# Audio tower block: a third recency product per head group on GpSimd, deviation moved, copies and router products reordered

**Profile.** The page is one execution under the profiler, slowest core; times in us unless marked ns, Lnnn a source line. Parts: engine busy times, 40 slices in busy tenths (PEclk is TensorE's granted clock), DMA queues, the critical chain, the costliest instruction groups (busy, mean ns, idle before and its releaser), DMA issues.

```text
span 1011.6 us, 28353 instructions
## 1 busy us (share of the span) xinstructions
PE 973.5 (96%) x9344; PEld 780.9 (77%) x9344; DVE 862.7 (85%) x1886; ACT 738.0 (73%) x1838; POOL 430.4 (43%) x710
## 2 busy tenths in 40 slices
PE   3799999999999999999999999899999999999997
PEld 2577777777777777777777766688888888888886
DVE  5789889889889989989989886588889888888886
ACT  2378787877887878787778766777777767777775
POOL 4356666576576576675675554209500000000000
PEclk8599999999999999999999999999999999999999
DMA  2322322322322323323223210111111111111111
GB/s 54 98 61 74 94 70 73 93 71 74 89 74 73 93 72 79 88 74 91 74 75 86 71 52 24 37 42 45 49 45 50 48 47 45 50 48 47 51 44 41
DMA packets 115002, 64.96 MB, mean 64 GB/s; under 512 B 74637, under 2 KB 113813, under 8 KB 114865
## 3 DMA queue, kind: packets, MB, share of 16 engines
q1 hardware_dynamic: 114145, 62.94, 23.0%
q10 hardware_dynamic: 720, 0.20, 0.1%
HBM read 15.36 MB, written 16.38 MB: 31 GB/s over the span
## 4 chain that ended last, share of the span: by engine, by line
PE 82%; DVE 10%; issue 3%; ACT 2%; DMA 2%; SPq 1%; ACTq 0%; DVEq 0%
PE ps_o L1342 11%; PE ps_st L1317 10%; PE ps_s L1290 9%; PE ps_st L1529 8%; PE ps_qk L1545 8%; PE ps_s L1529 8%; PE ps_in L1545 8%; DVE mx L916 5%; PE ps_tail L1556 2%; PE ps_st L1325 2%; PE ps_tail L1376 2%; PE ps_qk L1242 2%; PE ps_tail L1355 2%; PE ps_o L1399 1%; PE ps_tail L1372 1%
## 5 line engine op out<-in xcount | busy, mean ns | idle before, releaser
L700 ACT ACTIVATE pt<-ps_st 125x500 f32<-125x500 f32 x512 | 307.0, 601 | 134.0 <-PE ps_st L1325 124.8
L916 DVE TENSOR_REDUCE mx<-ps_s 125x2 f32<-125x500 f32 x512 | 336.2, 667 | 29.7 <-PE ps_s L1290 29.6
L1290 PE MATMUL ps_s<-stacks 96*125 96x250 bf16 x1024 | 201.3, 279 | 7.6 <-DVE mx L916 5.7
L1317 PE MATMUL ps_st<-stacks 100*125 100x250 bf16 x1024 | 204.0, 281 | 0.5 <-issue 0.5
L595 POOL TENSOR_TENSOR pt<-pt,factor 125x250 f32<-125x250 f32 x256 | 173.8, 692 | 50.7 <-ACT pt L700 49.9
L1136 DVE TENSOR_TENSOR stacks<-stacks 128x1000 bf16<-128x1000 f32 x128 | 154.0, 1203 | 4.4
L1290 PEld LDWEIGHTS ps_s<-stacks 96*125 96x125 bf16 x1024 | 123.2, 140 | 27.8 <-issue 13.0
L1317 PEld LDWEIGHTS ps_st<-stacks 100*125 100x125 bf16 x1024 | 117.3, 138 | 29.4 <-ACT pt L700 19.6
L1342 PE MATMUL ps_o<-pt,v_sb 125*17 125x250 f32 x2048 | 134.8, 381 | 0.0
L770 ACT ACTIVATE stacks<-ps_st,b_sel 128x250 f32<-128x250 f32 x256 | 99.3, 472 | 38.6 <-PE ps_st L1529 38.6
L1134 DVE CAST stacks<-stacks 128x1000 bf16<-128x1000 f32 x128 | 87.0, 679 | 43.3 <-PE ps_qk L1545 24.5
(11 more groups left out here) (211 smaller groups left out, 1646.2 us busy)
## 6 DMA issues: line engine op xcount, KB each, us to landing
stacks<-parts SPq DMA_DIRECT2D x384, 62.5 KB, 2.6
h_rows<-h_all SPq DMA_DIRECT2D x64, 125.0 KB
stacks<-h_rows SPq DMA_DIRECT2D x64, 125.0 KB
out_h<-stacks SPq DMA_DIRECT2D x64, 125.0 KB
wf<-in_w SPq DMA_DIRECT2D x16, 256.0 KB, 3.5
xq_rows<-xq SPq DMA_DIRECT2D x48, 62.5 KB
xe_rows<-xe SPq DMA_DIRECT2D x48, 62.5 KB, 2.3
x_raw<-in_x SPq DMA_DIRECT2D x16, 125.0 KB, 3.1
```

The source lines that it names most:

```text
L700: act.activation(pt[0:P, h, :, :].rearrange("p a t -> p (a t)"), ps_st[h % 2][0:P, 0:NT * T], ACT.Exp, scale=LAMBDA).then_inc(s_exp, 1)
L916: dve.tensor_reduce(mx[0:P, row.u % 2, h * NT:(h + 1) * NT], ps_s[h % 2][0:P, 0:NT * T].rearrange("p (a t) -> p a t", a=NT), AX_X, ALU.max ...
L1290: last = pe.matmul(ps_s[h % 2][0:P, t * T:(t + 1) * T], head(0, row, h, ROWS_MAX, t * P, P), head(1, row, h, ROWS_MAX, 0, T), start=True, ...
L1317: last = pe.matmul(ps_st[h % 2][0:P, t * T:(t + 1) * T], head(1, row, h, ROWS_ALL, t * P, P), head(0, row, h, ROWS_ALL, 0, T), start=(t == ...
```

**Old kernel.**

| what | value |
|---|---|
| time, median of 3 runs (lowest to highest) | 1010.98 us (1010.74 to 1011.02) |
| the profiled execution | 1013.42 us, its span 1011.6 us |
| busy over the span | PE 96%, DVE 85%, ACT 73%, POOL 43% |
| busy from 200 to 300 us | PE 99.58, DVE 90.17, ACT 80.64, POOL 65.08 us |
| chain that ended last, by engine | PE 82%, DVE 10%, issue 3%, ACT 2% |
| granted TensorE clock, 100 to 560 us | 1.00 |
| DVE L928 and L929, the terms of the second norm, mean of one | 169 and 530 ns |
| POOL L556, the last step of `deviation`, mean of one | 197 ns |
| POOL L571, high part of a weight piece, mean of one | 613 ns |
| POOL L548 and L550, `parts_of_x`, mean of one | 604 and 664 ns |

**Reference program.**

```python
h = tok(x)                                            # differences, two moving averages, linear
q, k, v = layernorm(h) @ w_qkv.T                      # 8 heads, 16 wide
attn = q @ k.T / 4
bias = where(pos <= 0, pos * log(0.9), 0)             # pos = key - query
h = h + softmax(attn + bias) @ v @ w_out.T + b_out
z = layernorm(h)
aw = softmax(z @ attn_w + attn_b, over tokens)
gates = softmax(sum(z * aw) @ gate_w + gate_b)        # top 2 of 8 experts per row
h = h + sum over the 2 of g * gelu(gelu(z @ w1[e] + b1[e]) @ w2[e] + b2[e])
```

**Change tried.** Three of four heads (0, 1, 2, 4, 5, 6) take the recency factor by GpSimd, and TensorE's `diag` matmul is left for heads 3 and 7. The two small operations that end the second norm's statistics go from VectorE to the front of GpSimd's `deviation`. The router's three products for each half row become two, by putting both halves of the weights side by side, and VectorE adds the terms. The turned outputs, the copies of ScalarE behind them and several once-a-group operations change their step.

```diff
-BY_POOL = 2
+BY_POOL = 3

 # gpsimd
 def deviation(row):
+    pool.wait_ge(s_ag2, row.count(NT))
+    if row.after(1):
+        pool.wait_ge(s_xn2, row.plus(-1).count(NT))
+    pool.tensor_scalar(ve2[0:P, 0, :], mv2[0:P, :, 1], EPS, None, ALU.add).then_inc(s_ve2, 1)
+    pool.tensor_scalar(ve2[0:P, 1, :], mv2[0:P, :, 0], -1.0, None, ALU.mult).then_inc(s_ve2, 1)
     pool.wait_ge(s_ve2, row.count(2))
...
-if h == 1 and begins_group(ahead) and ahead.group > 0:
+if h == 2 and begins_group(ahead) and ahead.group > 0:
     deviation_of_inputs(ahead.group)
-if h == 2 and begins_group(here) and here.group > 0:
+if h == 3 and begins_group(here) and here.group > 0:
     normed_low(here.group)
     parts_of_x(here.group)

 # scalar
-if h == 1 and begins_group(here) and here.group > 0:
+if h == 2 and begins_group(here) and here.group > 0:
     normed_high(here.group)
-if h == 5 and begins_group(ahead) and ahead.group > 0:
+if h == 6 and begins_group(ahead) and ahead.group > 0:
     rstd_wide(ahead.group)
-if h == 6 and old.exists:
+if h == 5 and i.exists:
+    o_out(i, 0)
+if h == 5 and old.exists:
     o_turned_out(old)
-if h == 6 and i.exists:
-    o_out(i, 0)
-if h == 6 and done.exists:
+if h == 5 and done.exists:
     norm2_hi(done)

 # vector
-    dve.tensor_scalar(ve[0:P, 0, :], mv[0:P, :, 1], EPS, None, ALU.add).then_inc(s_var, 1)
-    dve.tensor_scalar(ve[0:P, 1, :], mv[0:P, :, 0], -1.0, None, ALU.mult).then_inc(s_var, 1)
...
 def router_out(row):
-    dve.tensor_copy(sg_all[0:P, row.index, :, :].rearrange("p t e -> p (t e)"),
-                    ps_o[0:P, 0:NT * (1 + E)]).then_inc(s_sgo, 1)
+    terms = ps_o[0:P, 0:2 * NT * (1 + E)].rearrange("p (t a e) -> p t a e", t=NT, a=2)
+    dve.tensor_reduce(sg_all[0:P, row.index, :, :], terms.rearrange("p t a e -> p t e a"), AX_X,
+                      ALU.add).then_inc(s_sgo, 1)
...
+if h == 0 and begins_group(here) and here.group > 0:
+    normed_inputs(here.group)
-if h == 7 and begins:
-    normed_inputs(ahead.group)

 # tensor
 for t in range(NT):
-    dst = ps_o[0:P, t * (1 + E):(t + 1) * (1 + E)]
-    for n, (part, w) in enumerate(((0, wrh), (0, wrl), (1, wrh))):
-        last = pe.matmul(dst, xt_all[:, row.index, part, t * P:(t + 1) * P], w[:],
-                         start=(n == 0), stop=(n == 2))
+    dst = ps_o[0:P, 2 * t * (1 + E):2 * (t + 1) * (1 + E)]
+    of = xt_all[:, row.index, :, t * P:(t + 1) * P]
+    pe.matmul(dst, of[:, 0, :], wr[:].rearrange("p a e -> p (a e)"), start=True, stop=False,
+              skip_group_check=True)
+    last = pe.matmul(dst[:, 0:1 + E], of[:, 1, :], wrh, start=False, stop=True, skip_group_check=True)
...
+if h == 5 and old.exists:
+    turn_o(old)
 if h == 5 and done.exists:
     turn_norm2(done)
-if h == 6 and old.exists:
-    turn_o(old)
-if h == 6 and begins:
+if h == 7 and begins:
     turn_rstd(ahead.group, nxt if nxt.exists else None)
 if h == 7 and old.exists:
     project(old)
```

More of the change, by code:

```diff
@@ L220, in phases @@
         wrf = sb("wrf", [D, 1 + E])
-        wrh = sb("wrh", [D, 1 + E], BF16)
-        wrl = sb("wrl", [D, 1 + E], BF16)
+        wr = sb("wr", [D, 2, 1 + E], BF16)
+        wrh, wrl = wr[:, 0, :], wr[:, 1, :]
         power = sb("power", [D, NT * U])
@@ L907, in _ @@
             dve.wait_ge(s_wo, 16 * 3)
-            dve.tensor_copy(wrh[:], wrf[:]).then_inc(s_wr, 1)
+            dve.tensor_copy(wrh, wrf[:]).then_inc(s_wr, 1)
             dve.wait_ge(s_wr, 1)
-            dve.tensor_tensor(wrl[:], wrf[:], wrh[:], ALU.subtract).then_inc(s_wr, 1)
+            dve.tensor_tensor(wrl, wrf[:], wrh, ALU.subtract).then_inc(s_wr, 1)
             def score_max(row, h):
@@ L943, in norm2_aggregate @@
                 dve.wait_ge(s_st2, row.count(NT))
-                aggregate(row, st2, mv2, ve2, s_ag2, s_ve2)
+                if row.after(1):
+                    dve.wait_ge(s_ve2, row.plus(-1).count(2))
+                for t in range(NT):
+                    dve.bn_aggr(mv2[0:P, t, :], st2[0:P, t, :]).then_inc(s_ag2, 1)
             def o_normed(row):
@@ L955, in router_out @@
                 dve.wait_ge(s_sg, row.count())
-                dve.tensor_copy(sg_all[0:P, row.index, :, :].rearrange("p t e -> p (t e)"),
-                                ps_o[0:P, 0:NT * (1 + E)]).then_inc(s_sgo, 1)
+                terms = ps_o[0:P, 0:2 * NT * (1 + E)].rearrange("p (t a e) -> p t a e", t=NT, a=2)
+                dve.tensor_reduce(sg_all[0:P, row.index, :, :], terms.rearrange("p t a e -> p t e a"), AX_X,
+                                  ALU.add).then_inc(s_sgo, 1)
             def iteration(i):
-                scan, ahead, new, mid, nxt, old, done, past = (i.plus(k) for k in (7, 6, 3, 2, 1, -1, -2, -3))
+                scan, ahead, here, new, mid, nxt, old, done, past = (i.plus(k) for k in (7, 6, 5, 3, 2, 1, -1, -2, -3))
                 scans = begins_group(scan) and scan.group > 0
@@ L1430, in iteration @@
                         weigh(i, 0)
+                    if h == 5 and old.exists:
+                        turn_o(old)
                     if h == 5 and done.exists:
                         turn_norm2(done)
+                    if h == 7 and begins:
+                        turn_rstd(ahead.group, nxt if nxt.exists else None)
                     if h == 6 and old.exists:
-                        turn_o(old)
-                    if h == 6 and begins:
-                        turn_rstd(ahead.group, nxt if nxt.exists else None)
-                    if h == 7 and old.exists:
                         project(old)
```

**Forecast.** The prediction took TensorE to set the row pipeline's pace, busy 99.6 of 100 us. Its terms, 20 + 2 - 6 - 10 = 6 us less, gave 1005 us, with a range of 995 to 1013 us.

**After the run.** Change in run time: -0.53%.

| what | before | after |
|---|---|---|
| time, median (lowest to highest, runs) | 1010.74 us (1009.99 to 1011.02, 5) | 1005.39 us (1004.63 to 1005.54, 5) |
| ratio, 95% interval | | 0.9947 [0.9932, 0.9961] |
| the profiled execution and its span | 1013.42 us, 1011.6 us | 1005.39 us, 1003.6 us |
| 400 us of the pipeline (100 to 500): PE busy | 398.76 us | 381.63 us |
| the same: DVE, ACT, POOL busy | 360.52, 318.96, 257.14 us | 344.80, 324.62, 330.36 us |

The kernel is 5.4 us faster. Two things have to be put right in the part above. The diff as shown there leaves `project(old)` at step 7; in the changed kernel its condition is `h == 6`, so the projection moves one step ahead together with the turned outputs. And the row pipeline does not end at 579 us: its last iteration starts at 623.9 us before the change and at 618.9 us after it.

The account below looks back on a forecast made before the run.

Parts of the forecast that it names:

- the 4 us that it left to the steady rows: In the row pipeline's steady rows: TensorE's 20 us saved, less 6 us and 10 us for waits on GpSimd.
- TensorE's saving: Row pipeline: two identity products and two of six router products go from TensorE's path, 0.3 us per row, 20 us.
- GpSimd's work: GpSimd gains two multiplications and two small operations per row: 1.8 us on 5.9 us, fitting on average but not locally.
- GpSimd late for the first weighing: The weighing waits for GpSimd's third factor, losing about 0.1 us per row of the saving, 6 us.
- GpSimd late for the second weighing in row 3: Row 3 of eight: normed parts and a weight piece delay the seventh head's factor; TensorE waits 1.4 us, seven times: 10 us.
- VectorE's relief: VectorE loses 0.7 us of work per row, off the path except where group work bunches: 2 us gained.
- The way to a slower kernel: GpSimd late in rows 1 to 4 of each eight, passed on whole by the weighing: 1015 us; slower given 0.18.

**Why the prediction was right, and where it was not.**

The prediction was 1005 us and the time is 1005.4 us, faster, as forecast. That it came so close is in good part luck: the 4 us that it left to the steady rows did not come, and the last eight rows gave 3.9 us where it had 2 us.

The main cause of the gain is that the turned outputs, their copies and the projection come one step earlier. With these put back where they were the kernel takes 1014.6 us, 9.2 us more than with the move and more than before the change. The move spares TensorE a wait for ScalarE's copy of the turned outputs, 0.9 us in eight rows, and VectorE its wait for ScalarE's copy of the second norm, 17.9 us in 400 before the change and none after it.

The third factor that TensorE hands to GpSimd is not the cause. That alone makes the kernel 12 us slower (1022.5 against 1010.4 us), and the change without it takes 1002.7 us, no more than with it. The two small operations taken from VectorE give 1.9 us in the last eight rows and lose about as much in the steady ones (1005.2 us with them put back). The parts do not add up: each changes what the others wait for.

In the steady rows the gain of the move and the waits for GpSimd cancel. What is left of the 5.4 us comes for the most part from the last eight rows, where VectorE also does routing and TensorE waits for it: they fell from 70.3 to 66.4 us. With the two small operations put back they take 68.3 us, with the move of the outputs taken back 68.7 us.

**TensorE's saving, predicted as 0.3 us per row, 20 us in all.** Two identity products of 0.11 us went, 1.8 us in eight rows. The router went from 0.30 to 0.19 us only where it does not wait; in eight rows it held TensorE for 2.4 us before and 1.9 us after, and 0.5 us of new waiting takes that back. What was not seen is a third item, the projection: its first half takes 0.14 us, where three rows of four had 0.30 us, as it no longer waits for ScalarE's copy of the turned outputs. That is 0.9 us in eight rows. In 400 us TensorE's busy time fell from 398.8 to 381.6 us; over eight rows that is 73.5 to 70.3 us, 3.2 us less, where the prediction had 2.5 us.

**GpSimd's work, predicted as 1.8 us per row.** It was two factors of 0.689 us and two operations of 0.22 us, 1.8 us. An iteration takes 9.2 us on the average (73.8 us for eight), not the 9.0 us of the prediction.

**GpSimd late for the first weighing, predicted as 0.1 us per row.** Right in size, wrong in distribution: in eight rows it is 0.71 us in row 5 and 0.27 us in row 0, together 0.98 us or 0.12 us per row. In row 5 the backward average of VectorE (0.72 us) runs at the same time and the third factor takes 1.10 us instead of 0.67 us; this 0.43 us was not in the prediction's sum of durations, so the right size is partly luck too.

**GpSimd late for the second weighing in row 3, predicted as 1.4 us once in eight rows.** It was 0.71 us behind row 3 and 0.24 us behind row 2. Both kinds together are 1.9 us per eight rows, 15 us over 64 rows, against a predicted 16 us. With the same weight pieces split in rows 0, 1, 4 and 5 instead of 1 to 4, the waits behind rows 2 and 3 went and the kernel took 997.4 us, 8.0 us less than the changed kernel; but rows 1 and 4 then waited 0.98 us before the first weighing, and in 400 us the wait before both weighings fell only from 10.5 to 9.5 us. The rest of the gain is in waits for VectorE (1.2 us less) and for a transfer (1.7 us less), and a part is unexplained.

**What was left out of the sum: waits that nothing in the prediction names.** TensorE idles 3.4 us in eight rows, and only 1.9 us of them are before the weighing. The others are before the router (0.27 us in every fourth row), before the turned outputs (0.7 us in row 1, VectorE late) and before scores (a transfer). The router waits for ScalarE's copy of the weighed values, and the trace shows why (changed kernel, chain of waits):

```profile
370.15 0.50 ACT xq L658
370.64 0.38 ACT o_sb L718
```

The first of these copies, the normed inputs, now stands right ahead of the second, where the diff has moved it. No run took that move back by itself, so its price is argued and not shown. In all, idle time rose by 3.2 us per eight rows where busy time fell by 3.2 us. So the steady part, for which I had predicted 4 of 20 us to remain, gained nothing: 73.76 and 73.70 us.

**VectorE's relief, predicted as 2 us where group work bunches.** The lighter list gave 1.9 us, all in the last eight rows, where the routing stands. The rest of the 3.9 us there goes with the move of the outputs, whose worth for VectorE and ScalarE the prediction does not have: 2.3 us are lost when it is taken back. By chance these 3.9 us replaced the 4 us that the steady part had been expected to give.

**The way to a slower kernel, GpSimd late in rows 1 to 4 of each eight.** It came in part: rows 2 and 3 waited, 0.24 and 0.71 us, and rows 1 and 4 did not. How much hangs on the order of GpSimd's list shows with the third factor alone, where the deviation of the inputs stays ahead of it: TensorE waits 1.0 us in rows 2 and 6 and the time is 1022.5 us, beyond the 1015 us named for this way. In the changed kernel the deviation stands behind the third factor.

**What to carry to other kernels.**

When work goes from a full engine to one with spare time, lay its list out row by row: the average (7.6 of 9.2 us) says it fits, and the rows that also carry once-a-group work decide. Shift that work before giving the move up; the same pieces in other rows were worth 8.0 us here. And once the bounding engine has idle time, removing one wait mostly uncovers the next: with the two operations put back on VectorE the wait before the weighing fell by 8.4 us in 400, the wait for VectorE rose by 7.2 us, and the time stayed. Last, look at the stretch in which another engine is on the path too: here eight rows of 64 gave 3.9 of the 5.4 us.

**What the hardware showed that I had not expected.**

A GpSimd product of 125x250 took 0.67 us at the median, and 1.10 us when VectorE's scan over SBUF (0.72 us) had begun 0.08 us before it: it ended 0.46 us behind the scan. The Trainium skill, "SBUF — State Buffer", section "SBUF: two separate sides", says that VectorE with two SBUF inputs and a GpSimd instruction that reads SBUF take a shared pair of ports as an exclusive lock, the one that starts later blocked for the whole instruction. The trace agrees that the product is held up, though if nothing of it ran before the scan's end at 317.38 us it would have ended at 318.05 us, and it ended at 317.84 us. It agrees on who is held up, too: with the two small operations back on VectorE a product had begun 0.05 us before the scan, and there the product took 0.67 us and the scan 1.15 us.

A short wait of a weight load can hide in a busy figure. The first half of the projection took 0.29 us on TensorE's chain with its load waiting for ScalarE and 0.14 us without, and TensorE counts as busy all the time in both.
